# Router logits taken from the residual during the third aggregation, and eight expert weight halves split by GpSimd through DRAM

## The chip, the cores and the metric

The kernel runs on one core of one Trainium2 chip. The core has five engines that each work through their own list of instructions and meet at semaphores: TensorE (PE) multiplies, VectorE (DVE) and ScalarE (ACT) do element-wise work, GpSimd (POOL) does element-wise work and indirect transfers, and SyncE (SP) issues transfers. The metric is the device time of one execution in microseconds; lower is better.

## The reference

The input is 2500 nodes with 256 features and a list of 42500 edges. What is computed, cut to what matters here (`LN` is layer norm without gain):

```python
xn = LN(x)
h0 = xn
for l in 0, 1, 2:                     # edge convolution: mean over a node's edges
    h[l+1] = relu(mean_over_edges(concat(h[l][dst], h[l][src] - h[l][dst]) @ W[l] + b[l]))
r = x + concat(h0, h1, h2, h3) @ Wf + bf + mix(xn)          # the residual
t = LN(r)
logits = t @ Wr + br                  # 256 -> 8 experts, the best two are taken
y = sum over the two experts of weight_e * (gelu(LN(t) * g_e + b_e) @ W1_e + b1_e) @ W2_e + b2_e
out = r + y
```

(the gelu is taken between the two products of an expert). W1 and W2 of an expert are 256 x 1024 and 1024 x 256.

## The kernel before

All products run in 16-bit parts: a 32-bit number is held as a high part and a low part (`_hi`, `_lo`), and a product is three 16-bit matmuls (the helper `three`, lines 1229 to 1231). Splitting a weight half of an expert (`ew_raw[i]`, 128 partitions x 2048 numbers, 1 MB; i = 2e for W1 and 2e + 1 for W2, sixteen in all) takes one ScalarE instruction for the high part (`high_weights`, line 1130) and one VectorE instruction for the low part (`low_weights`, line 749).

Nodes are held in 20 tiles of 128 (NT), or 5 chunks of 512 (NC; the last has 452). The order of work is written out by hand for each engine, and semaphores tie the engines together. From the first third of the run on:

- **Three layers of aggregation** (l = 0, 1, 2). In each, TensorE first makes 20 tiles of the neighbours' messages (not in layer 0, where an earlier stage did it); ScalarE and VectorE take them out of PSUM (`g_high`, `g_out`). Then for each chunk TensorE does `own` (12 matmuls) and `neighbours` (line 1435, 80 matmuls over the 20 source tiles `s_`), ScalarE takes the own part out of PSUM (line 1143), GpSimd masks it (line 472), and VectorE and ScalarE build the new features (`new_h`: line 771 `mean`, line 777 `pre`, line 1148, line 781). PSUM banks alternate between chunks, so a chunk's `new_h` may come late by most of a chunk, except that VectorE's `g_out` of the next layer stands behind `new_h` of the last chunk.
- In layer 2, after chunks 2 and 3, ScalarE and VectorE also split weight halves 0 to 5 (`SPLIT_AFTER`), whose raw data SP loads as the adjacency `at` comes free, chunk by chunk.
- **The last product** (`f3`): 20 tiles; VectorE adds each to the residual `acc` (line 797) and takes its statistics (lines 800, 803). `acc` already holds everything of the residual but h3 @ Wf3 since the start of layer 2.
- **A barrier** of all five engines. SP comes to it after it has issued the last five raw loads, which wait for `f3`.
- **The router**: standard deviations (two rounds between ScalarE and VectorE), the second norm `xn2` (8 tiles on VectorE, 12 on ScalarE, line 1168), then for ten pairs of tiles four transposes on TensorE (line 1479), a copy out of PSUM by ScalarE (line 1177), and four 32-bit matmuls with `wr` (line 1485). Meanwhile ScalarE and VectorE split halves 6 to 14.
- **The sorting**: VectorE takes the best two of each row (from line 826), ranks them with three matmuls, and builds the list of which node stands in which slot of which block of 128 (up to line 907; half 15 is split in between, at line 891). SP writes `acc` to `ysum` and `xn2` to `xrows` in DRAM in that time.
- **The experts**: GpSimd gathers rows of `xrows` (line 488) for 44 blocks, and TensorE, bound by its 96 matmuls a block, works until the end; GpSimd adds the results to `ysum`, and SP copies it out.

## Time and profile before

| | us |
|---|---|
| median of 3 runs | 924.16 (923.45 to 926.72) |
| the profiled execution, its own time | 924.95 |
| its span, first to last instruction | 923.2 |
| TensorE busy | 799.4 (87%) |
| VectorE busy | 546.9 (59%) |
| ScalarE busy | 387.5 (42%) |
| GpSimd busy | 192.0 (21%) |
| granted TensorE clock, mean | 0.938 of 2.4 GHz |

A share of busy time is a mean over stages with different limits, and a stretch in which TensorE idles is also one in which its clock may fall. The timeline and the chain of waits tell which engine a stage hangs on.

### The profile page before, as it was taken

The page shows a single profiled execution, that of the slowest core. Times are in us where ns is not written, and L with a number is a line of the kernel's source. Part 1 is how long each engine was busy: PE and PEld are TensorE (multiplying, and loading weights), DVE is VectorE, ACT ScalarE, POOL GpSimd, SP SyncE. Part 2 cuts the span into 40 slices and gives each one's busy share as a digit, 9 for nine tenths or more (in the row PEclk, how much of TensorE's full clock was granted, in tenths as well). Part 3 has the DMA queues.
Part 4 walks back from the last instruction along what each step waited for, and adds up shares of the span by engine and source line. Part 5 has one row for each costly group of instructions (what it writes and reads, how often), then busy time and mean ns, then how long its engine had stood idle before and what let it go on. Part 6 is the DMA issues. An engine that isn't in the chain of part 4 may idle for free.

```text
span 923.2 us, 19397 instructions
## 1 busy us (share of the span) xinstructions
PE 799.4 (87%) x6517; PEld 538.8 (58%) x6518; DVE 546.9 (59%) x1002; ACT 387.5 (42%) x888; POOL 192.0 (21%) x182
## 2 busy tenths in 40 slices
PE   0589967999899999999999999473699999999991
PEld 0455554564344544444444446472699999999980
DVE  6889986761841351111511248598577777777760
ACT  1568867541021121110211132660466666666660
POOL 4401210000011001110000011100254444444431
PEclk9999969999999999999999999655799999999996
DMA  9100000000000000000001353841132333222324
GB/s 292 32 1 1 2 1 1 2 1 2 1 0 0 1 0 1 0 0 1 0 1 45 124 193 138 310 152 45 30 46 45 48 49 51 46 45 45 47 38 125
DMA packets 32269, 45.27 MB, mean 49 GB/s; under 512 B 3285, under 2 KB 28165, under 8 KB 32037
## 3 DMA queue, kind: packets, MB, share of 16 engines
q1 hardware_dynamic: 22936, 32.45, 10.3%
q0 software_dynamic: 8768, 12.20, 8.2%
q8 instruction: 25, 0.41, 0.2%
q10 hardware_dynamic: 524, 0.10, 0.1%
q14 instruction: 16, 0.12, 0.0%
...
## 4 chain that ended last, share of the span: by engine, by line
PE 73%; DVE 16%; ACT 5%; issue 2%; DMA 1%; SPq 1%; POOL 0%; POOLq 0%; DVEq 0%; ACTq 0%
PE ps L1435 26%; PE ps L1229 13%; PE ps L1230 13%; PE ps L1231 13%; DVE mem L638 3%; DVE mem L758 2%; PE ps L1485 2%; DVE mem L654 1%; DVE mem L640 1%; PE ps L1266 1%; DVE mem L645 1%; PE ps L1508 1%; PE ps L1479 1%; ACT mem L1054 1%; DVE mem L582 1%
## 5 line engine op out<-in xcount | busy, mean ns | idle before, releaser
L1229 PE MATMUL ps<-mem 128*128 128x128 f16 (+3 forms) x1376 | 328.6, 264 | 10.8 <-DVE mem L756 3.9
L1230 PE MATMUL ps<-mem 128*128 128x128 f16 (+3 forms) x1376 | 330.6, 265 | 0.0
L1231 PE MATMUL ps<-mem 128*128 128x128 f16 (+3 forms) x1376 | 330.2, 264 | 0.0
L1435 PE MATMUL ps<-mem 128*128 (+2 forms) x1200 | 255.4, 374 | 1.1 <-DVE mem L524 1.1
L1435 PEld LDWEIGHTS ps<-mem 128*128 128x128 f16 x1200 | 117.3, 98 | 136.5 <-ACT mem L1054 1.2
L1229 PEld LDWEIGHTS ps<-mem 128*128 128x128 f16 (+1 forms) x1376 | 135.0, 98 | 42.4 <-issue 7.8
L1231 PEld LDWEIGHTS ps<-mem 128*128 128x128 f16 (+1 forms) x1376 | 135.2, 98 | 31.8
L1230 PEld LDWEIGHTS ps<-mem 128*128 128x128 f16 (+1 forms) x1376 | 135.0, 98 | 28.8
L1203 ACT ACTIVATE mem<-ps,mem 128x128 f32<-128x128 f32 x352 | 101.1, 382 | 86.2 <-PE ps L1231 86.2
L771 DVE TENSOR_TENSOR mem<-ps,mem 128x512 f32 (+2 forms) x30 | 19.0, 674 | 188.0 <-PE ps L1435 187.2
L472 POOL TENSOR_TENSOR mem<-mem 128x512 f32<-128x512 f32 (+1 forms) x30 | 38.0, 1286 | 392.2 <-ACT mem L1143 285.1
L1148 ACT ACTIVATE mem<-mem 128x512 f32 (+2 forms) x30 | 18.1, 620 | 229.7 <-DVE mem L777 229.7
L495 POOL DMA_INDIRECT ysum<-mem x44 | 69.9, 1588 | 125.7 <-ACT mem L1192 120.9
L938 DVE TENSOR_TENSOR mem<-mem 128x1024 f16<-128x1024 f32 x44 | 55.6, 1264 | 30.5 <-ACT mem L1208 30.5
L1054 ACT ACTIVATE mem<-ps 128x320 f16<-128x320 f32 x160 | 63.0, 434 | 15.2 <-PE ps L1266 13.3
L934 DVE COPY mem<-mem 128x4096 f16 x44 | 54.0, 1227 | 25.7 <-issue 25.7
L1266 PE MATMUL ps<-mem 128*128 128x80 f16 x640 | 45.7, 205 | 19.9 <-ACT mem L1054 17.0
L488 POOL DMA_INDIRECT mem<-xrows,mem x44 | 46.2, 1050 | 79.2 <-DVE mem L907 58.3
L1266 PEld LDWEIGHTS ps<-mem 128*128 128x128 f16 x640 | 36.1, 101 | 43.5 <-ACT mem L1054 19.3
L638 DVE TENSOR_TENSOR mem<-mem 128x2048 f16<-128x2048 f16 x40 | 54.2, 1355 | 6.0 <-PE ps L1266 4.2
L1114 ACT ACTIVATE mem<-ps 128x256 f32 (+1 forms) x60 | 22.8, 383 | 58.7 <-PE ps L1231 32.2
L1208 ACT ACTIVATE mem<-mem 128x1024 f16<-128x1024 f32 x44 | 46.5, 1057 | 1.4
...
## 6 DMA issues: line engine op xcount, KB each, us to landing
...
```

Of the source, the lines that this page charges most:

```text
L495: pool.indirect_dma_start(out=ysum, out_offset=bass.IndirectOffsetOnAxis(ap=y_row[:, b:b + 1], axis=0), in_=y_out[:, b % 2], in_offset=Non ...
L638: v.tensor_tensor(src_hot[b % 2], iota_p.rearrange("p (o n) j -> p o n j", o=1).to_broadcast([P, BG // 2, P, 2]), lo_b.to_broadcast([P, BG ...
L934: v.tensor_copy(w1_now[:, u].rearrange("p s k h -> p (s k h)"), mem[:, bass.ds(e * EWN + W1_HI, 2 * KD * H)]).then_inc(S("e_w1"), 1)
L938: v.tensor_tensor(h_lo[:, u], hf[:, u], h_hi[:, u], ALU.subtract).then_inc(S("e_lo"), 1)
L1054: a.activation(at[:, c * NT:(c + 1) * NT, o:o + UNIT * GW].rearrange("p s (g d) -> p s g d", d=GW), ps[:, 6 + u % 2, 0:UNIT * KEYS].rearra ...
L1203: ins = a.activation(hf[:, u, j], ps[:, 2 * u + j // 4, (j % 4) * P:(j % 4 + 1) * P], ACT.Gelu, bias=cols[:, bass.ds(KH * e + j, 1)], scal ...
L1208: a.activation(h_hi[:, u], hf[:, u], ACT.Copy).then_inc(S("e_hi"), 1)
L1229: pe.matmul(out_, w_hi, x_hi, start=first, stop=False)
L1230: pe.matmul(out_, w_hi, x_lo, start=False, stop=False)
L1231: return pe.matmul(out_, w_lo, x_hi, start=False, stop=last)
L1266: ins = pe.matmul(ps[:, 6 + u % 2, i * KEYS:(i + 1) * KEYS], src_hot[b % 2][:, k, :, j], key_hot[b % 2][:, k, :, j], start=True, stop=True)
L1435: ins = pe.matmul(ps[:, bass.ds(2 * (c % 2) + f, 1), 0:n], g_[:, s_, f * P:(f + 1) * P], at[:, bass.ds(c * NT + s_, 1), 0:n], start=s_ == ...
```

## The change

The stage with transposes and 32-bit matmuls behind the barrier is removed. A row's logits are those of the residual itself with centred router weights, divided by the row's deviation. So they can be summed from two parts: one from `acc` as it stands in layer 2, one from h3. TensorE does the first during the aggregation of layer 2 (chunks 1 to 3, five groups of four tiles: eight transposes at source tile 3 or 11, sixteen small 16-bit matmuls at source tile 7 or 15, with a copy by ScalarE and a subtraction by VectorE between); chunk 0 holds the preparation of the router weights. The second part is eight more columns of the last product (`D + NE` instead of `D`), which ScalarE copies out (`l_late`).

The weight halves 8 to 15 are no longer split by ScalarE and VectorE. In layers 0 and 1 GpSimd splits them in 32 pieces of 128 x 512 (three instructions a piece), SP loads each piece and writes its two parts to a new DRAM tensor `wsplit`, and SP loads the finished 2 MB of each expert back, two experts ahead of the barrier and two behind it, ahead of `ysum` and `xrows` in its queue. Halves 6 and 7 join the ones that are split after chunk 3. VectorE does no tile of the second norm any more; ScalarE does all 20. ScalarE's tables are loaded ahead.

```diff
-Y_DVE = 8
-SPLIT_AFTER = ((), (), (0, 1), (2, 3, 4, 5))
+SPLIT_AFTER = ((), (), (0, 1), (2, 3, 4, 5, 6, 7))
 IN_LAYER = sum(len(p) for p in SPLIT_AFTER)
-BESIDE = 2 * NE - IN_LAYER - 9
-EARLY = 9
+L_PARTS = {1: (0, 1), 2: (2, 3), 3: (4,)}
...
+PIECE = 512
+NPIECE = 4 * (2 * NE - IN_LAYER)
+NFIRST = 8
+PIECES_IN = {(0, 1): range(0, 3), (0, 2): range(3, 6), (0, 3): range(6, NFIRST)}
+PIECES_IN.update({(1, c): range(NFIRST + 5 * c, min(NFIRST + 5 * c + 5, NPIECE)) for c in range(NC)})
...
+    def piece_in(p):
+        i, q = IN_LAYER + p // 4, p % 4
         e, w = divmod(i, 2)
-        if i < RAW_IN_AT:
-            sp.wait_ge(S("agg"), 2 * NC + -(-(8192 * i + 12288 + 8192) // (AT_B // NC)))
-        if i == RAW_IN_AT:
-            sp.wait_ge(S("f3"), NT)
+        raw = piece(p)[0]
+        if p:
+            sp.wait_ge(S("pieces"), p if p <= NFIRST else p - 1)
+        if p == NFIRST + 1:
+            sp.wait_ge(S(f"piece_out{(NFIRST - 1) % 2}"), 32 * ((NFIRST - 1) // 2 + 1))
+        rows = (I["L0_ffn_W1"], I["L0_ffn_W2"])[w][e].rearrange("(k p) n -> p k n", p=P)
+        if w == 0:
+            o = (q % 2) * PIECE
+            sp.dma_start(raw, rows[:, q // 2, o:o + PIECE]).then_inc(S(f"piece_in{p % 2}"), 16)
+        else:
+            sp.dma_start(raw.rearrange("p (k n) -> p k n", n=D), rows[:, 2 * q:2 * q + 2, :]).then_inc(S(f"piece_in{p % 2}"), 16)
+
+    def piece_out(p):
+        i, q = IN_LAYER + p // 4, p % 4
+        e, w = divmod(i, 2)
+        sp.wait_ge(S("pieces"), p + 1)
+        for h, part in enumerate(piece(p)[1:]):
+            o = 4096 * w + 2048 * h + PIECE * q
+            sp.dma_start(wsplit[e - NE // 2, :, o:o + PIECE], part).then_inc(S(f"piece_out{p % 2}"), 16)
+
+    sp.wait_ge(S("agg"), 1)
+    for p in range(NPIECE + 1):
+        if p > NFIRST and p < NPIECE:
+            piece_in(p)
+        if p:
+            piece_out(p - 1)
+        if p <= NFIRST:
+            piece_in(p)
+
+    for i in range(IN_LAYER):
+        e, w = divmod(i, 2)
+        sp.wait_ge(S("agg"), 2 * NC + -(-(8192 * i + 12288 + 8192) // (AT_B // NC)))
         src = (I["L0_ffn_W1"], I["L0_ffn_W2"])[w][e].rearrange("(k p) n -> p k n", p=P)
         sp.dma_start(ew_raw[i].rearrange("p (k n) -> p k n", k=(KD, KH)[w]), src).then_inc(S(f"ew_in{e}"), 16)
...
+    for u in range(2):
+        sp.wait_ge(S(f"piece_out{u}"), 32 * (NPIECE // 2))
+    for e in range(NE // 2, NE):
+        if e == NE // 2:
+            sp.wait_ge(S("ew_lo"), IN_LAYER)
+        if e == NE // 2 + 1:
+            sp.wait_ge(S("agg"), 3 * NC)
+        if e == NE // 2 + 2:
+            barrier(sp)
+            sp.wait_ge(S("f3"), NT)
+        sp.dma_start(mem[:, e * EWN:(e + 1) * EWN], wsplit[e - NE // 2]).then_inc(S("w_late"), 16)
...
+        sp.wait_ge(S("y"), 4 * (q + 1))
...
+            for p in PIECES_IN.get((l, c), ()):
+                raw, hi, lo = piece(p)
+                pool.wait_ge(S(f"piece_in{p % 2}"), 16 * (p // 2 + 1))
+                if 0 < p < NFIRST:
+                    pool.wait_ge(S(f"piece_out{(p - 1) % 2}"), 32 * ((p - 1) // 2 + 1))
+                if p >= NFIRST + 2:
+                    pool.wait_ge(S(f"piece_out{p % 2}"), 32 * (p // 2))
+                pool.tensor_scalar(hi, raw, WS, None, ALU.mult).then_inc(S("piece_hi"), 1)
+                pool.wait_ge(S("piece_hi"), 2 * p + 1)
+                pool.tensor_scalar(raw, raw, WS, None, ALU.mult).then_inc(S("piece_hi"), 1)
+                pool.wait_ge(S("piece_hi"), 2 * p + 2)
+                pool.tensor_tensor(lo, raw, hi, ALU.subtract).then_inc(S("pieces"), 1)
...
+        if l == 2:
+            for u in range(2):
+                v.wait_ge(S(f"piece_out{u}"), 32 * (NPIECE // 2))
+            v.tensor_tensor(wf3_f, wf3_hi, wf3_lo, ALU.add).then_inc(S("router_dve"), 1)
...
+            for i in L_PARTS.get(c, ()):
+                v.wait_ge(S("accT_in"), i + 1)
+                v.tensor_tensor(accT_lo.rearrange("p (b n) -> p b n", n=512), ps[:, 4 + 2 * (c % 2):6 + 2 * (c % 2), :], accT_hi.rearrange("p (b n) -> p b n", n=512), ALU.subtract).then_inc(S("accT_lo"), 1)
+                v.wait_ge(S("l_sum"), i + 1)
+                sums = ps[:, 4 + 2 * (c % 2), 0:8 * NE].rearrange("p (t h e) -> p t h e", h=2, e=NE)
+                step(v.tensor_copy(l_early[:, 4 * i:4 * i + 4, :], sums[:, :, 0]))
+                v.tensor_tensor(l_early[:, 4 * i:4 * i + 4, :], sums[:, :, 1], l_early[:, 4 * i:4 * i + 4, :], ALU.add).then_inc(S("l_early"), 1)
...
+    v.wait_ge(S("l_late"), NT)
+    v.tensor_tensor(logit, l_early, l_late, ALU.add)
...
-    for t in range(Y_DVE):
-        v.tensor_scalar(xn2[:, t, :], acc[:, t, :], mv[:, t, 0:1], rs[:, t:t + 1], ALU.subtract, ALU.mult).then_inc(S("y_first"), 1)
-    for i in range(IN_LAYER, IN_LAYER + EARLY):
-        low_weights(i)
-    v.wait_ge(S("logits"), NT // 2)
...
-        if c < BESIDE:
-            low_weights(IN_LAYER + EARLY + c)
...
-    for i in range(IN_LAYER + EARLY + BESIDE, 2 * NE):
-        low_weights(i)
+    v.wait_ge(S("w_late"), 16 * (NE // 2))
...
+            for i in L_PARTS.get(c, ()):
+                a.wait_ge(S("accT"), i + 1)
+                if i:
+                    a.wait_ge(S("l_sum"), i)
+                a.activation(accT_hi.rearrange("p (b n) -> p b n", n=512), ps[:, 4 + 2 * (c % 2):6 + 2 * (c % 2), :], ACT.Copy).then_inc(S("accT_in"), 1)
...
+    for t in range(NT):
+        a.wait_ge(S("f3_acc"), t + 5)
+        a.activation(l_late[:, t, :], ps[:, BANK[t % 4], D:D + NE], ACT.Copy).then_inc(S("l_late"), 1)
...
-    for h in range(NT // 2):
-        if h:
-            high_weights(IN_LAYER + h - 1)
-        a.wait_ge(S("yT"), h + 1)
-        if h >= 2:
-            a.wait_ge(S("logits"), h - 1)
-        a.activation(yT[:, h % 2], ps[:, h % 2, :].rearrange("p (k n) -> p k n", n=P), ACT.Copy).then_inc(S("yT_in"), 1)
-
+    for t in range(8):
+        second_norm(t)
...
+        def router_weights(c):
+            pe.wait_ge(S("wr_in"), 32)
+            pe.wait_ge(S("own"), 2 * NC * l + 2)
+            for k in range(KD):
+                ins = pe.matmul(ps[:, 4, 0:NE], ones, wr[:, k], start=k == 0, stop=k == KD - 1)
+            ins.then_inc(S("router_pe"), 1)
+            pe.wait_ge(S("router_dve"), 1)
+            for k in range(KD):
+                for q in range(KD):
+                    ins = pe.transpose(ps[:, 5, k * D + q * P:k * D + (q + 1) * P], wf3_f[:, q, k * P:(k + 1) * P], ident)
+            ins.then_inc(S("router_pe"), 1)
+
+        def last_to_logits(c):
+            pe.wait_ge(S("router_act"), 1)
+            pe.wait_ge(S("router_dve"), 2)
+            for q in range(KD):
+                for k in range(KD):
+                    ins = pe.matmul(ps[:, 4, NE + q * NE:NE + (q + 1) * NE], wf3T[:, k, q * P:(q + 1) * P], wrc[:, k], start=k == 0, stop=k == KD - 1)
+            ins.then_inc(S("router_pe"), 1)
+
+        def turn_residual(c, i):
+            pe.wait_ge(S("own"), 2 * (NC * l + c) + 2)
+            pe.wait_ge(S("l_early"), i) if i else None
+            for u in range(8):
+                t, k = 4 * i + u // KD, u % KD
+                ins = pe.transpose(ps[:, 4 + 2 * (c % 2) + u // 4, (u % 4) * P:(u % 4 + 1) * P], acc[:, t, k * P:(k + 1) * P], ident)
+            ins.then_inc(S("accT"), 1)
+
+        def logits(c, i):
+            pe.wait_ge(S("accT_lo"), i + 1)
+            pe.wait_ge(S("router_dve"), 3)
+            for u in range(8):
+                t, k = u // KD, u % KD
+                sums, turned = ps[:, 4 + 2 * (c % 2), 2 * t * NE:2 * (t + 1) * NE], slice(u * P, (u + 1) * P)
+                pe.matmul(sums, accT_hi[:, turned], wr2[:, k], start=k == 0, stop=False)
+                ins = pe.matmul(sums[:, 0:NE], accT_lo[:, turned], wr2[:, k, 0:NE], start=False, stop=k == KD - 1)
+            ins.then_inc(S("l_sum"), 1)
+
+        def early_logits(c, s_):
+            if c == 0 and s_ == 8:
+                router_weights(c)
+            if c == 0 and s_ == 14:
+                last_to_logits(c)
+            for q, i in enumerate(L_PARTS.get(c, ())):
+                if s_ == 3 + 8 * q:
+                    turn_residual(c, i)
+                if s_ == 7 + 8 * q:
+                    logits(c, i)
...
-            ins = three(ps[:, BANK[t % 4], 0:D], ht_hi[:, k, n], ht_lo[:, k, n], wf3_hi[:, k], wf3_lo[:, k], k == 0, k == KD - 1)
+            ins = three(ps[:, BANK[t % 4], 0:D + NE], ht_hi[:, k, n], ht_lo[:, k, n], wf3x_hi[:, k], wf3x_lo[:, k], k == 0, k == KD - 1)
...
-    for h in range(NT // 2 + 1):
-        if h < NT // 2:
-            if 2 * h < Y_DVE:
-                pe.wait_ge(S("y_first"), 2 * h + 2)
-            else:
-                pe.wait_ge(S("y"), 2 * h + 2 - Y_DVE)
-            if h >= 2:
-                pe.wait_ge(S("yT_in"), h - 1)
-            for i in range(2 * KD):
-                t, k = 2 * h + i // KD, i % KD
-                ins = pe.transpose(ps[:, h % 2, i * P:(i + 1) * P], xn2[:, t, k * P:(k + 1) * P], ident)
-            ins.then_inc(S("yT"), 1)
-        if h:
-            pe.wait_ge(S("yT_in"), h)
-            for i in range(2 * KD):
-                t, k = 2 * (h - 1) + i // KD, i % KD
-                ins = pe.matmul(ps[:, 2, t * NE:(t + 1) * NE], yT[:, (h - 1) % 2, i], wr[:, k], start=k == 0, stop=k == KD - 1)
-            ins.then_inc(S("logits"), 1)```

**TensorE in layer 2.** Before, chunks 0 to 3 are a loop; this is the start of the neighbour matmuls (line 1435) of one pass, behind the last matmul of `own`:

```order
L1231 MATMUL ps<-mem 128x512
L1435 ISA [waits g_lo]
L1435 REGISTER_ALU
L1435 MATMUL ps<-mem 128x512 x2
L1435 ISA
L1435 MATMUL ps<-mem 128x512 x2
L1435 ISA
L1435 MATMUL ps<-mem 128x512 x4
```

Now the chunks are written out; this is the same place in chunk 1 (1327 is the old 1231, 1586 the old 1435; 1554 turns the residual, 1563 and 1564 are the logits):

```order
L1327 MATMUL ps<-mem 128x512
L1586 MATMUL ps<-mem 128x512 [waits g_lo]
L1586 MATMUL ps<-mem 128x512 x11
L1554 MATMUL ps<-mem 128x128 [waits own]
L1554 MATMUL ps<-mem 128x128 x7
L1586 MATMUL ps<-mem 128x512 x16
L1563 MATMUL ps<-mem 128x16 [waits router_dve,accT_lo]
L1564 MATMUL ps<-mem 128x8
```

Two waits that were not there now stand in TensorE's list inside a chunk: one for ScalarE's `own` of the same chunk, one for VectorE's low part of the turned residual.

**GpSimd in layer 0.** Before, it does nothing but mask the own parts of the chunks; this is the end of the loop over layers:

```order
L472 TENSOR_TENSOR mem<-mem 128x512 [waits own]
L471 REGISTER_ALU
L472 TENSOR_TENSOR mem<-mem 128x452 [waits own]
L471 REGISTER_ALU
L472 TENSOR_TENSOR mem<-mem 128x452 [waits own]
L467 REGISTER_ALU
L467 COMPARE_AND_BRANCH
```

Now (524 is the old 472) three instructions a piece stand between the masks of two chunks; here the masks up to chunk 1 of layer 0 and the first piece behind them:

```order
L524 TENSOR_TENSOR mem<-mem 128x512 [waits own] x3
L532 TENSOR_SCALAR mem<-mem 128x512 [waits piece_in0]
L534 TENSOR_SCALAR mem<-mem 128x512 [waits piece_hi]
L536 TENSOR_TENSOR mem<-mem 128x512 [waits piece_hi]
L532 TENSOR_SCALAR mem<-mem 128x512 [waits piece_out0,piece_in1]
```

The mask of the next chunk stands behind these pieces and behind their transfers.

**SP around the barrier** (a wait for `phase` is the barrier). Before:

```order
L379 DMA mem<-L_ffn_W 128x8x256 [waits f3]
L379 DMA mem<-L_ffn_W 128x2x1024
L379 DMA mem<-L_ffn_W 128x8x256
L379 DMA mem<-L_ffn_W 128x2x1024
L379 DMA mem<-L_ffn_W 128x8x256
L383 DMA ysum<-mem 128x4x256 [waits phase]
L383 DMA ysum<-mem 128x4x256 x4
L384 DMA ysum<-mem 128x256
L390 DMA xrows<-mem 128x4x256 [waits y_first] x2
```

Now:

```order
L436 DMA mem<-wsplit 128x8192 [waits ew_lo,piece_out1,piece_out0]
L436 DMA mem<-wsplit 128x8192 [waits agg]
L436 DMA mem<-wsplit 128x8192 [waits f3,phase]
L436 DMA mem<-wsplit 128x8192
L439 DMA ysum<-mem 128x4x256 x5
L440 DMA ysum<-mem 128x256
L443 DMA xrows<-mem 128x4x256 [waits y] x5
L445 DMA mem<-L_ffn_b 128x2048
```

SP's barrier no longer stands behind the loads that wait for `f3`, and two transfers of 2 MB now stand between the barrier and `ysum`.

## Rows read from the trace of the kernel before

**Rows 1.** The page's row of granted TensorE clock, 40 slices of 23.1 us

```profile
PEclk9999969999999999999999999655799999999996
```

**Rows 2.** Timeline of DVE and ACT around the barrier: start us, us, instruction, [idle before]

```profile
567.65 0.75 DVE L797 SCALAR_TENSOR_TENSOR mem<-ps,mem 128x256 f32<-128x256 f32 x2
...
581.99 0.29 DVE L803 BATCH_NORM_AGGREGATE mem<-mem 128x2 f32<-128x6 f32 x2
...
584.67 0.31 ACT L1162 ACTIVATE mem<-mem 128x20 f32<-128x20 f32 x1 [1.02 <-SPq L312]
...
586.69 0.18 DVE L815 SCALAR_TENSOR_TENSOR mem<-mem 128x20 f32<-128x20 f32 x1
```

**Rows 3.** Timeline of the router and the sorting, to the first gather

```profile
617.41 1.46 DVE L826 MAX8 mem<-mem 128x8 f32<-128x8 f32 x20
...
632.63 2.28 DVE L749 SCALAR_TENSOR_TENSOR mem<-mem 128x2048 f16<-128x2048 f32 x1
...
645.21 0.21 DVE L907 SCALAR_TENSOR_TENSOR mem<-mem 128x47 uint32<-128x47 f32 x1
646.20 0.99 POOL L488 DMA_INDIRECT mem<-xrows,mem  x1 [58.26 <-DVE mem L907]
```

**Rows 4.** Timeline of layer 2, chunks 3 and 4: PE, ACT, DVE

```profile
529.20 17.43 PE L1435 MATMUL ps<-mem 128*128 x80
...
533.47 1.25 ACT L1143 ACTIVATE mem<-ps,mem 128x512 f32<-128x512 f32 x2
...
564.22 1.16 DVE L771 TENSOR_TENSOR mem<-ps,mem 128x452 f32<-128x452 f32 x2 [3.09 <-PE ps L1435]
```

**Rows 5.** Timeline of PE, small and 32-bit matmuls elsewhere in the run

```profile
14.74 0.70 PE L1238 MATMUL ps<-mem 128*128 128x5 f16 x21 [14.74 <-DVE mem L558]
...
46.99 0.60 PE L1326 MATMUL ps<-mem 128*128 128x128 f32 x4
47.43 0.38 PE L1229 MATMUL ps<-mem 128*128 128x512 f16 x1
...
139.32 0.95 PE L1355 MATMUL ps<-mem 128*128 128x1 f32 x8
```

**Rows 6.** Groups by line of POOL: busy us, mean ns | idle before

```profile
L472 POOL TENSOR_TENSOR mem<-mem 128x512 f32<-128x512 f32 x24 | 29.6, 1252 | 336.9 <-ACT mem L1143 229.8 <-DVE mem L756 107.1
L458 POOL TENSOR_TENSOR mem<-mem 128x512 f16<-128x512 f32 x11 | 13.0, 1184 | 74.3 <-ACT mem L1049 74.3
...
L453 POOL TENSOR_TENSOR mem<-mem 128x512 f32<-128x512 f32 x3 | 4.7, 1590 | 1.9 <-DVE mem L621 1.9
...
L404 POOL MEMSET mem<- 128x512 f32 x1 | 0.5, 524 | 0.3 <-POOLq L1575 0.3
```

**Rows 7.** Transfers, page part 6: size, median us from issue to landing

```profile
mem<-dpair SPq DMA_DIRECT2D x1, 167.0 KB, 2.3
```

**Rows 8.** Timeline of SP: the issue of b2 (start us, us)

```profile
634.94 0.34 SPq L393 DMA_DIRECT2D mem<-L_ffn_b  x1
```

**Rows 9.** Two windows: PE, PEld, DVE, ACT, POOL busy, clock, DMA share, GB/s

```profile
580.00:610.00 30.00, 18.50 (x89) 18.12 (x90) 20.29 (x32) 25.00 (x31) 3.18 (x9) 0.55 1.01 354
610.00:620.00 10.00, 6.65 (x33) 6.56 (x32) 9.69 (x41) 5.67 (x5) 0.00 (x0) 0.50 0.01 3
```

**Rows 10.** Timeline of POOL's masks and DVE's `pre` in layers 0 and 1

```profile
260.48 2.31 POOL L472 TENSOR_TENSOR mem<-mem 128x512 f32<-128x512 f32 x2 [18.29 <-ACT mem L1143]
...
302.49 1.28 DVE L777 TENSOR_TENSOR mem<-mem 128x512 f32<-128x512 f32 x2
...
319.53 1.16 DVE L777 TENSOR_TENSOR mem<-mem 128x452 f32<-128x452 f32 x2
...
347.95 2.27 POOL L472 TENSOR_TENSOR mem<-mem 128x512 f32<-128x512 f32 x2 [40.63 <-ACT mem L1143]
...
442.42 1.16 DVE L777 TENSOR_TENSOR mem<-mem 128x452 f32<-128x452 f32 x2
```

**Rows 11.** Timeline of POOL in layer 2, the mask of chunk 3

```profile
534.21 4.39 POOL L472 TENSOR_TENSOR mem<-mem 128x512 f32<-128x512 f32 x2 [21.19 <-ACT mem L1143]
```

More of the change, by code:

```diff
@@ L466, in _ @@
             pool.wait_ge(S("rcnt"), NC)
-            with pool.Fori(0, 3) as l:
+            for l in range(3):
                 for c in range(NC):
@@ L811, in _ @@
             v.tensor_tensor(var2, var2, rstd, ALU.mult).then_inc(S("stats"), 1)
+            step(v.scalar_tensor_tensor(logit, logit, 1.0 / WS, rstd.rearrange("p (t o) -> p t o", o=1).to_broadcast([P, NT, NE]), ALU.mult, ALU.mult))
+            v.wait_ge(S("wr_in"), 32)
+            step(v.tensor_tensor(logit, logit, br.rearrange("p (o e) -> p o e", o=1).to_broadcast([P, NT, NE]), ALU.add))
             v.wait_ge(S("std"), 3)
@@ L1422, in own @@
                     pe.wait_ge(S("h_lo"), 2 * (NC * l + c) + 2)
+                    if l == 2 and c == 2:
+                        pe.wait_ge(S("router_dve"), 4)
+                    if l == 2 and c > 2:
+                        pe.wait_ge(S("l_early"), L_PARTS[c - 2][-1] + 1)
                     for f in range(2):
@@ L1432, in neighbours @@
                     for s_ in range(NT):
+                        if l == 2:
+                            early_logits(c, s_)
                         for f in range(2):
@@ L1448, in _ @@
                     pe.wait_ge(S("rcnt"), NC)
-                with pe.Fori(1 if l == 0 else 0, NC - 1) as c:
-                    own(c, 512)
-                    neighbours(c, 512)
+                if l < 2:
+                    with pe.Fori(1 if l == 0 else 0, NC - 1) as c:
+                        own(c, 512)
+                        neighbours(c, 512)
+                else:
+                    for c in range(NC - 1):
+                        own(c, 512)
+                        neighbours(c, 512)
                 own(NC - 1, LASTC)
```

58 lines of the change are left out of this document (41 added, 17 removed).

## Prediction

> **What bounds the kernel now.** I read the page's rows of 40 slices first, then the timeline around the stage that the change touches, then TensorE's timeline inside layer 2. The reader is to see three stages. Up to the end of the last product TensorE hardly waits: a chunk of layer 2 is 80 matmuls in 17.4 us behind 12 of `own`, with nothing between [rows 4]. From slice 26 on the granted clock falls [rows 1]: that is the stretch between the barrier and the experts, where TensorE mostly waits at the low level (0.50 of 2.4 GHz, 1.2 GHz) [rows 9]. From there to the end the experts are bound by TensorE, and nothing in that stage is edited. So the time moves by what layer 2 grows, and by how much earlier the first gather can start.
>
> Before, VectorE is through with the last product at 581.99 + 0.29 = 582.28, the barrier opens only for SP, and ScalarE starts its first root at 584.67 [rows 2]. The statistics are ready at 586.87 [rows 2]; then comes the stage that is removed, and the search for the best two starts at 617.41 [rows 3]. The list of rows is ready at 645.42, and the first gather goes out at 646.20 [rows 3].
>
> **The change part by part.**
>
> *Layer 2, more work for TensorE.* Nothing covers it, since TensorE has no gap there. A 32-bit 128 x 128 transpose costs at most 0.15 (0.60 for 4), and by the start of the next matmul (47.43 - 46.99 for four) 0.11 each [rows 5]; I take 0.11. A 16-bit matmul with few columns costs 0.70 / 21 = 0.033 [rows 5]; for 16 columns with a new weight load I take 0.04. A 32-bit one with few columns costs 0.95 / 8 = 0.12 [rows 5]. So the preparation in chunk 0 is 4 transposes and 6 small 32-bit matmuls, 0.44 + 0.7 = 1.1 us, and a group is 8 x 0.11 + 16 x 0.04 = 1.5 us, five of them 7.6 us.
>
> *The two new waits.* Between the turn and the logits of a group stand four source tiles, 16 matmuls of 0.216 = 3.5 us. ScalarE's copy of 1024 columns and VectorE's subtraction are each about twice the 128 x 512 forms (1.25 / 2 = 0.63 for ScalarE in [rows 4]; VectorE's 452 columns 0.58), so 1.2 and 1.2 and about 0.4 of handing over: 2.8 us. That fits, as long as both engines are free. For ScalarE's `own` it doesn't in chunk 3: it stands behind the copies of two weight halves and ends at 533.47 + 1.25 = 534.72, while TensorE comes to source tile 3 at 529.20 + 12 x 0.216 = 531.8 (17.43 / 80 is 0.218) [rows 4]. That is a stall of 2.9 us. Layer 2 grows by 1.1 + 7.6 + 2.9 = **11.6 us**.
>
> *Two more halves after chunk 3.* VectorE was idle for 3.09 us before chunk 4's `mean` [rows 4]; two halves at 2.28 [rows 3] take 4.6, so `new_h` comes 1.5 late, and a little more since ScalarE's last `own` and GpSimd's mask are pushed back too: I take **2.0 us**. All of it reaches the end of the last product, which is VectorE's pace: 582.28 - 567.65 = 14.63 us for 20 tiles, 0.73 a tile, begun when `new_h` ends [rows 2]. Eight more columns make a tile of TensorE's six matmuls 6 x 264 / 2.4 = 0.66 us, still under 0.73: nothing. ScalarE's copies of eight columns hide behind the same pace.
>
> *The barrier.* SP isn't late to it any more: it opens 0.2 after VectorE instead of at 584.6, **-2.2 us**. So ScalarE's first root comes at 584.67 + 11.6 + 2.0 - 2.2 = 596.1.
>
> *The router.* The way from the first root to the statistics stays 586.87 - 584.67 = 2.2 us [rows 2]; two small operations on the logits add 0.5. The search starts at 598.8 instead of 617.41, **-18.6**. (The stage that goes took 30.5 us between 586.87 and 617.41.) Half 15 goes out of the sorting, -2.3 with its step [rows 3]. The list is ready at 645.42 - 18.6 - 2.3 = **624.5**.
>
> *What the gather waits for besides.* `xrows` must be in DRAM. Behind the barrier at 595.9 SP's queue now holds 2 x 2.10 MB of finished weights, 2.75 MB of `ysum`, 2.62 MB of `xrows`: 9.57 MB. The same kind of burst ran at 354 GB/s with the engines at a share of 1.01 from 580 to 610, and was over then [rows 9]: 27.0 us, and 2.3 for the last to land [rows 7], **625.3**. ScalarE is done with its 20 tiles before 612, so it doesn't hold the writes. Queue and sorting are ready within 1 us of each other; whichever is last, the first gather goes out at about 625.8 instead of 646.2, -20.4. The load of b2 (1 MB), which lay hidden before [rows 8], now shares the engines with the first gathers: +0.7.
>
> By the Trainium skill (DMA: Bandwidth & Descriptors, Bandwidth) a 16 MB load reaches 425 GB/s. An estimate from that page's figure, 9.57 MB in 22.5 us, would have the queue ready 4 us before the sorting. The row of this kernel, 354, was taken with the same `ysum` and `xrows` in the burst. The gather would come 0.8 us earlier by the page than by the row.
>
> *GpSimd in layers 0 and 1.* A piece is one two-input operation, 1.18 with a 16-bit result, and two one-input operations, which the trace doesn't show. From below they cost the 0.52 of a memset of that size, from above the 1.18 to 1.59 of the two-input ones [rows 6]. I take 1.0 each, between the two: 3.5 us with 0.3 of waits, bounds 2.5 to 4.3. In layer 1 the buffers are double: two pieces take a wait, three issues of 0.34 [rows 8], a landing of 2.3 [rows 7] and a piece, 0.1 + 1.0 + 2.3 + 3.5 = 6.9, so 3.5 each, bounds 3.0 to 4.3. The mask of chunk 4 stands behind 20 pieces: from 350.2 [rows 10], with four masks of 2.3 and about 5 lost to VectorE's operations, it ends at 350.2 + 20 x 3.5 + 9 + 5 = 434 and is wanted at 442.4 [rows 10]. It holds up to 3.9 us a piece. In layer 0 the buffer is single, a piece takes 6.9 (bounds 5.9 to 7.7): from 260.48 + 2.31 = 262.8, the end of chunk 1's mask [rows 10], come three pieces (the first already loaded), a mask and three, a mask and two, a mask: 17.3 + 2.3 + 20.7 + 2.3 + 13.8 + 2.3, less the landings that pass beside the masks (some 2 us twice), ends chunk 4's mask at 262.8 + 54.7 = 317.5, wanted at 319.53; chunk 3's comes about 1 late for 302.49 [rows 10]. So nothing is lost, but layer 0 has only 2 us of slack. TensorE's list isn't touched until its next messages need `new_h`, about 2 us later.
>
> A rule of the Trainium skill speaks against this part. First the row: the two masks of chunk 3 in layer 2, which run beside a weight half on VectorE, take 4.39 us instead of 2 x 1.25 [rows 11, 6]. GPSIMD Engine Reference (Specifications) says that GpSimd's port is shared with VectorE and contended by its operations with two SBUF inputs; the row agrees. In layers 0 and 1 VectorE runs such operations for 2.6 us a chunk, which is why 5 us stand in the sum for GpSimd; VectorE's own are not longer in that row's stretch.
>
> **The sum**: against the profiled execution's own time, 924.95 - 20.4 + 0.7 = **905.2**; that execution is 0.8 over the median of the runs shown, so 905.
>
> **Rivals.**
> 1. *GpSimd is late at the end of layers 0 and 1.* For it: 2 us of slack in layer 0, and a price taken between far bounds. At the upper bound layer 1 is late by 20 x (4.3 - 3.9) = 8, layer 0 by about 6: 905 + 5 to 14, so 910 to 919.
> 2. *The queue holds the gathers.* For it: the finished weights are 16 KB runs from DRAM, a shape that the trace doesn't have. At 290 GB/s 33 us instead of 27: 911.
> 3. *The groups cost more.* With 0.1 for a small matmul (the 16-bit load alone may be the pace) +5, and if ScalarE or VectorE answer 1 us late in each group, +5 more: 910 to 915.
> 4. *Slower than before: GpSimd sets the pace of layer 1.* The whole gain of 19.7 is gone when 20 x (p - 3.9) and the layer 0 part together pass it, at a piece of p = 4.6 to 4.9 us. At 5.2 it is 26 and 10 more: 940. Against it: it needs one-input operations slower than the slowest two-input one of 1.59, or a landing of 4 us or more.
> 5. *No change*: a wait inside a chunk of several us in each group, as in chunk 3, 5 x 3 = 15, and 2 of rival 1: 922.
>
> **How the numbers follow.** What I forecast has a chance of 0.55, rival 1 0.17, rival 2 0.08, rival 3 0.10, rival 4 0.06, rival 5 0.04. The forecast's own range is 900 to 909: 16 matmuls at 0.03, or a stall in chunk 3 that isn't there, give 4 less. To leave out no more than 2 in 10 the range must take in rivals 2 and 3 and most of rival 1, and leaves out 4 and 5: 899 to 915. A measurement of this kernel tells about 0.5% (4.6 us) from no change. All of the forecast and rivals 1 to 3 but their upper end are faster by more: 0.88. Within 0.5%: rival 5 and the end of 1 and 4, 0.05. Slower: 0.07.
>
> **What would show it.** GpSimd's pieces of 3.5 us, done before 450; the last `pre` of layers 0 and 1 within 1 us of before relative to its chunk. Chunks 1 and 2 of layer 2 longer by 3 us, chunk 3 by 4.5 with a wait for ScalarE's `own`. The barrier opening for VectorE or ScalarE at 596. The search at 599, the first gather at 625 to 626, with `xrows` landing beside it. From the first gather to the end as before, 277 us. Wrong it would be by a gap of TensorE at the start of layers 1 or 2 (rival 1 or 4), a gather that waits for `xrows` after 628 (rival 2), or chunks 1 and 2 longer by 5 us (rival 3).

## The result, and the profile after

| | before | after |
|---|---|---|
| median of 17 runs each | 923.8 us | 917.4 us |
| after over before | | 0.9925 (0.9909 to 0.994) |
| the profiled execution, its own time | 924.95 | 915.33 |
| its span | 923.2 | 913.6 |

The gain is 6.5 us where 19 were predicted. To find the rest, the two traces are laid beside each other. The unchanged stages ahead of the aggregation end at different times in different profiled executions (from 211.9 to 219.0 us in those of this study), so every time below is counted from T0, the start of TensorE's first neighbour matmuls in layer 0. Timelines of PE of before and of after:

```profile
215.07 17.43 PE L1435 MATMUL ps<-mem 128*128 128x512 f16 x80 [1.06 <-DVE mem L524]
```

```profile
211.88 17.43 PE L1586 MATMUL ps<-mem 128*128 128x512 f16 x80 [1.06 <-DVE mem L588]
```

| event, us from T0 | before | after | stage grew by | predicted |
|---|---|---|---|---|
| GpSimd's first mask of layer 1 | 132.9 | 141.0 | +8.1 | 0 |
| GpSimd's first mask of layer 2 | 255.5 | 270.2 | +6.6 | 0 |
| ScalarE's first root | 369.6 | 396.9 | +12.5 | +11.4 |
| first gather | 431.1 | 425.8 | -32.6 | -31.8 |
| end of the span | 708.1 | 701.7 | -1.1 | +0.7 |

(The masks of before stand at 347.95 [rows 10] and 470.59, the root at 584.67 [rows 2], the gather at 646.20 [rows 3].) The stages that the change is about came out within 2 us of their terms. All of the miss is in the two layers ahead of them, 14.7 us, where the prediction had nothing.

**The end of layer 1.** GpSimd's timeline of after, the end of the pieces of chunk 3 and the mask of chunk 4 (532 and 534 are the one-input operations, 536 the two-input one, 524 the mask):

```profile
444.17 1.15 POOL L536 TENSOR_TENSOR mem<-mem 128x512 f16<-128x512 f32 x1
445.29 1.49 POOL L532 TENSOR_SCALAR mem<-mem 128x512 f16<-128x512 f32 x1
446.86 1.49 POOL L534 TENSOR_SCALAR mem<-mem 128x512 f32<-128x512 f32 x1
448.43 1.16 POOL L536 TENSOR_TENSOR mem<-mem 128x512 f16<-128x512 f32 x1
449.54 2.04 POOL L524 TENSOR_TENSOR mem<-mem 128x452 f32<-128x452 f32 x2
```

A piece has no wait inside it and takes 448.43 - 444.17 = 4.26 us. VectorE's timeline at that place shows who waits: `mean` (859) is done in time, `pre` (865) stands 3.23 us for GpSimd, and the first message of layer 2 is taken out behind it (587, 588):

```profile
446.29 1.17 DVE L859 TENSOR_TENSOR mem<-ps,mem 128x452 f32<-128x452 f32 x2 [12.08 <-PE ps L1586]
450.69 2.33 DVE L865 TENSOR_TENSOR mem<-mem 128x452 f32<-128x452 f32 x2 [3.23 <-POOL mem L524]
452.95 1.65 DVE L869 SCALAR_TENSOR_TENSOR mem<-mem 128x452 f16<-128x452 f32 x2
454.51 0.41 DVE L587 SCALAR_TENSOR_TENSOR mem<-ps,mem 128x256 f32 x1
```

And TensorE, which has made four messages and needs a free bank:

```profile
451.06 0.38 PE L1327 MATMUL ps<-mem 128*128 128x512 f16 x1
455.42 0.61 PE L1325 MATMUL ps<-mem 128*128 128x512 f16 x1 [3.98 <-DVE mem L588]
455.82 0.63 PE L1326 MATMUL ps<-mem 128*128 128x512 f16 x1
456.24 0.63 PE L1327 MATMUL ps<-mem 128*128 128x512 f16 x1
...
460.43 0.38 PE L1325 MATMUL ps<-mem 128*128 128x512 f16 x1
460.64 0.38 PE L1326 MATMUL ps<-mem 128*128 128x512 f16 x1
```

Behind the gap of 3.98 us the matmuls start every 0.43 us instead of every 0.216: TensorE is at its lower level, 1.2 GHz (the granted clock from 455.4 to 459.8 is 0.50), and comes back to 2.4 only at about 460.2. Eleven matmuls at 0.21 more each are 2.3 us, so the gap costs 6.3, nearly all of the 6.6 in the table.

**The end of layer 0.** There is one buffer, and each piece also waits for its own load (timeline of POOL, the last two pieces ahead of chunk 3's mask):

```profile
292.19 1.49 POOL L532 TENSOR_SCALAR mem<-mem 128x512 f16<-128x512 f32 x1 [3.64 <-DMA mem<-L_ffn_W]
...
300.16 1.49 POOL L532 TENSOR_SCALAR mem<-mem 128x512 f16<-128x512 f32 x1 [3.67 <-DMA mem<-L_ffn_W]
...
304.42 2.26 POOL L524 TENSOR_TENSOR mem<-mem 128x512 f32<-128x512 f32 x2
```

A piece takes 300.16 - 292.19 = 8.0 us, not 6.9: 0.8 of the difference is GpSimd's arithmetic (4.26 instead of 3.5), 0.3 the wait for the load (3.7 instead of 3.4). The last mask ends 111.2 us from T0 (321.05 + 2.04), where `pre` of before began at 104.5 (319.53, [rows 10]), and the same chain follows on VectorE and TensorE:

```profile
322.19 1.92 DVE L865 TENSOR_TENSOR mem<-mem 128x452 f32<-128x452 f32 x2 [5.75 <-POOL mem L524]
```

```profile
326.22 0.61 PE L1325 MATMUL ps<-mem 128*128 128x512 f16 x1 [5.80 <-DVE mem L588]
```

5.8 us of gap and ten matmuls at the lower level (granted clock 0.50 from 326.2 to 330.2), 2.1, are 7.9 of the 8.1.

**Layer 2** went about as the sum had it. ScalarE's high part of `h3` marks the end of a chunk. Before, the ends of chunks 0 to 3 are 19.86 us apart; these are the ends of chunks 1 and 2 (timeline of ACT):

```profile
508.87 1.23 ACT L1148 ACTIVATE mem<-mem 128x512 f16<-128x512 f32 x2 [17.47 <-DVE mem L777]
...
528.73 1.23 ACT L1148 ACTIVATE mem<-mem 128x512 f16<-128x512 f32 x2 [17.47 <-DVE mem L777]
```

After, the ends of chunks 0 to 4 (1247 is the old 1148, 1240 the own part):

```profile
502.18 1.23 ACT L1247 ACTIVATE mem<-mem 128x512 f16<-128x512 f32 x2 [6.93 <-DVE mem L865]
...
524.58 1.23 ACT L1247 ACTIVATE mem<-mem 128x512 f16<-128x512 f32 x2 [9.07 <-DVE mem L865]
...
546.99 1.23 ACT L1247 ACTIVATE mem<-mem 128x512 f16<-128x512 f32 x2 [9.07 <-DVE mem L865]
551.72 1.25 ACT L1240 ACTIVATE mem<-ps,mem 128x512 f32<-128x512 f32 x2
...
572.54 1.23 ACT L1247 ACTIVATE mem<-mem 128x512 f16<-128x512 f32 x2 [16.49 <-DVE mem L865]
...
592.30 1.12 ACT L1247 ACTIVATE mem<-mem 128x452 f16<-128x452 f32 x2 [4.16 <-DVE mem L865]
```

Chunks 1 and 2 take 22.4, which is 2.54 more for two groups, 1.27 a group. Chunk 3 takes 25.55, 5.7 more for one group. `own` starts 4.7 us behind the high part (551.72 - 546.99) instead of the 1.1 of chunks 1 and 2, since two weight halves stand between, and TensorE shows the wait (timeline of PE):

```profile
553.02 1.97 PE L1554 MATMUL ps<-mem 128*128 128x128 f32 x8 [2.81 <-ACT mem L1240]
```

2.81 against the 2.9 of the prediction; but here the clock falls behind it too (the eight transposes take 1.97 instead of the 1.04 of chunk 1), and the stall costs 5.7 - 1.3 = 4.4.

**Barrier to gather.** The timelines of ACT, DVE and POOL, and the window of 30 us behind the barrier (columns as in [rows 9]):

```profile
608.73 0.31 ACT L1264 ACTIVATE mem<-mem 128x20 f32<-128x20 f32 x1 [0.82 <-DVEq L329]
...
611.05 1.45 DVE L911 MAX8 mem<-mem 128x8 f32<-128x8 f32 x20
...
636.71 0.21 DVE L990 SCALAR_TENSOR_TENSOR mem<-mem 128x47 uint32<-128x47 f32 x1
...
637.69 1.04 POOL L552 DMA_INDIRECT mem<-xrows,mem  x1 [25.77 <-DMA xrows<-mem]
```

```profile
608.00:638.00 30.00, 8.80 (x46) 6.63 (x46) 25.33 (x137) 12.06 (x24) 3.41 (x10) 0.54 0.96 349
```

The search starts 2.3 behind the root (2.7 predicted), the list is ready 25.9 later (25.7 predicted), and the queue ran at 349 GB/s (354 taken). The gather goes out 0.77 behind the list, which is ready at 636.92; before it was 0.78 behind the list of 645.42 [rows 3], with `xrows` long landed. So although the profile names the DMA, as the last to come of two, it costs nothing that can be seen. These lines answer to [rows 2, 3, 9].

### The profile page after: what moved, and what is told of

The parts are those of the page before. It is cut to its first block, busy times and chain, and to the rows that moved or that the text cites. A ratio compares the mean times of both kernels' runs of the same rounds, so it can differ in the third digit from the quotient of the medians.

```text
span 913.6 us, 19512 instructions
## 1 busy us (share of the span) xinstructions
PE 787.9 (86%) x6533; PEld 524.1 (57%) x6534; DVE 545.4 (60%) x1009; ACT 381.2 (42%) x905; POOL 326.4 (36%) x278
## 4 chain that ended last, share of the span: by engine, by line
PE 51%; DVE 17%; POOL 15%; ACT 5%; DMA 4%; SPq 3%; issue 3%; POOLq 0%; ACTq 0%; DVEq 0%
PE ps L1325 12%; PE ps L1326 12%; PE ps L1327 12%; PE ps L1586 9%; POOL mem L532 5%; POOL mem L534 5%; POOL mem L536 4%; DVE mem L702 3%; DMA mem<-L_ffn_W 2%; DVE mem L822 2%; SPq L439 2%; DVE mem L718 1%; POOL mem L524 1%; DVE mem L704 1%; DVE mem L813 1%
## 5 line engine op out<-in xcount | busy, mean ns | idle before, releaser
L1325 PE MATMUL ps<-mem 128*128 128x128 f16 (+4 forms) x1376 | 331.6, 266 | 22.8 <-DVE mem L588 9.8
L1326 PE MATMUL ps<-mem 128*128 128x128 f16 (+4 forms) x1376 | 333.4, 266 | 0.0
L1327 PE MATMUL ps<-mem 128*128 128x128 f16 (+4 forms) x1376 | 332.8, 266 | 0.0
L1586 PE MATMUL ps<-mem 128*128 (+2 forms) x1200 | 257.9, 374 | 1.1 <-DVE mem L588 1.1
L1586 PEld LDWEIGHTS ps<-mem 128*128 128x128 f16 x1200 | 117.2, 98 | 134.2 <-ACT mem L1136 1.2
L1325 PEld LDWEIGHTS ps<-mem 128*128 128x128 f16 (+1 forms) x1376 | 135.5, 98 | 56.1 <-issue 19.8
L1327 PEld LDWEIGHTS ps<-mem 128*128 128x128 f16 (+1 forms) x1376 | 135.9, 99 | 33.4 <-issue 2.6
L1326 PEld LDWEIGHTS ps<-mem 128*128 128x128 f16 (+1 forms) x1376 | 135.6, 99 | 29.8 <-issue 2.1
L524 POOL TENSOR_TENSOR mem<-mem 128x512 f32<-128x512 f32 (+1 forms) x30 | 37.6, 1272 | 262.6 <-ACT mem L1240 155.7
L1247 ACT ACTIVATE mem<-mem 128x512 f32 (+2 forms) x30 | 18.3, 620 | 213.0 <-DVE mem L865 213.0
L859 DVE TENSOR_TENSOR mem<-ps,mem 128x512 f32 (+2 forms) x30 | 19.0, 674 | 132.4 <-PE ps L1586 131.6
L552 POOL DMA_INDIRECT mem<-xrows,mem x44 | 46.3, 1051 | 47.5 <-DMA xrows<-mem 25.8
L532 POOL TENSOR_SCALAR mem<-mem 128x512 f16<-128x512 f32 x32 | 50.5, 1577 | 21.9 <-DMA mem<-L_ffn_W 21.8
L534 POOL TENSOR_SCALAR mem<-mem 128x512 f32<-128x512 f32 x32 | 47.9, 1498 | 2.7
```

What stands on the lines that cost most here:

```text
L532: pool.tensor_scalar(hi, raw, WS, None, ALU.mult).then_inc(S("piece_hi"), 1)
L534: pool.tensor_scalar(raw, raw, WS, None, ALU.mult).then_inc(S("piece_hi"), 1)
L1325: pe.matmul(out_, w_hi, x_hi, start=first, stop=False)
L1326: pe.matmul(out_, w_hi, x_lo, start=False, stop=False)
L1327: return pe.matmul(out_, w_lo, x_hi, start=False, stop=last)
L1586: ins = pe.matmul(ps[:, bass.ds(2 * (c % 2) + f, 1), 0:n], g_[:, s_, f * P:(f + 1) * P], at[:, bass.ds(c * NT + s_, 1), 0:n], start=s_ == ...
```

## The experiments

Each run was timed in five rounds beside the kernel before, whose median was 923.3 in the first four, 924.35 in the next four and 925.6 in the last two. These medians differ by up to 2.3 us, so a difference of times between two groups of runs is no better than that.

### Where the lateness comes from: GpSimd's arithmetic

The added lines cut every piece to 8 of its 512 columns:

```diff
+                        raw, hi, lo = raw[:, 0:8], hi[:, 0:8], lo[:, 0:8]
                         pool.tensor_scalar(hi, raw, WS, None, ALU.mult).then_inc(S("piece_hi"), 1)
```

> Each of the three instructions of a GpSimd piece works on 8 columns instead of 512 (the rest of the parts of halves 8 to 15 is left out); transfers, waits and order stay. Theory (GpSimd's arithmetic makes the ends of layers 0 and 1 late): TensorE's gaps of 5.8 us at 326.2 and 4.0 us at 451.4 and the stretches at the low clock behind them go, the first mask of layer 2 comes 14.7 us earlier against the run's start, and the time falls from 917.4 to 903. Rival (the transfers of the pieces, or what layer 2 itself holds, make it late): less than 4 us fall away, 913 or more.

904.2 us, ratio 0.9791 (0.9767 to 0.9816). No gap of TensorE at the ends of layers 0 and 1 is left; the first masks stand 133.7 and 256.4 us from T0, 13.9 earlier than in the changed kernel. The pieces' transfers alone cost nearly nothing (0.8 us in layer 0). With GpSimd in time the kernel takes the predicted 905.

The second run makes the same cut under `if p < NFIRST:`, so for the eight pieces of layer 0 alone.

> The same cut for the first eight pieces alone, those in layer 0. Theory (two separate losses, one at the end of each layer): the gap before layer 1 goes with what the low clock adds behind it, about 8 us, the one before layer 2 stays at 4.0: 909.5. Rival (GpSimd is one chain that is late as a whole, so what layer 0 gives back is lost again in layer 1): 915 to 917.

907.5 us, 0.9828 (0.9795 to 0.986). The first mask of layer 1 is back at 132.9 from T0, and the gap before layer 2 is as it was (timeline of PE):

```profile
449.46 0.60 PE L1327 MATMUL ps<-mem 128*128 128x512 f16 x1 [4.00 <-DVE mem L590]
```

So the two losses are separate: 8.1 in layer 0, and in layer 1 5.7 here, where the low stretch behind the gap is eight matmuls long instead of eleven.

### The price of the one-input operation

```diff
-                        pool.tensor_scalar(hi, raw, WS, None, ALU.mult).then_inc(S("piece_hi"), 1)
+                        pool.tensor_tensor(hi, raw, ws_c.to_broadcast([P, PIECE]), ALU.mult).then_inc(S("piece_hi"), 1)
...
-                        pool.tensor_scalar(raw, raw, WS, None, ALU.mult).then_inc(S("piece_hi"), 1)
+                        pool.tensor_tensor(raw, raw, ws_c.to_broadcast([P, PIECE]), ALU.mult).then_inc(S("piece_hi"), 1)
```

> The two multiplications by 64 of a piece are two-input operations with a 128 x 1 column of 64 repeated along the row, instead of operations with a constant. Nothing is left out. Theory (the price of the one-input operation, 1.49 us where 1.0 was taken, is the failed term): the form costs the 1.15 to 1.2 of the other two-input operations, a piece 3.6 instead of 4.26, a chunk of layer 1 20.7 instead of 24.1, its last mask comes on time, layer 0 is late by 1 or 2 instead of 6: 904 to 907. Rival (a repeated operand costs GpSimd as much as a constant or more): 1.5 us each, 917.

904.0 us, 0.9788 (0.9763 to 0.9813): 13.4 us by the medians, from one operation exchanged for another that computes the same. By the two ratios it is 12.7, and in the two traces the first gather comes 11.6 earlier from T0 (414.2 instead of 425.8). The groups of POOL, of the changed kernel first (busy us, mean ns | idle before), then of this run:

```profile
L532 POOL TENSOR_SCALAR mem<-mem 128x512 f16<-128x512 f32 x32 | 50.5, 1577 | 21.9 <-DMA mem<-L_ffn_W 21.8
L534 POOL TENSOR_SCALAR mem<-mem 128x512 f32<-128x512 f32 x32 | 47.9, 1498 | 2.7
L536 POOL TENSOR_TENSOR mem<-mem 128x512 f16<-128x512 f32 x32 | 37.4, 1169 | 2.7
```

```profile
L538 POOL TENSOR_TENSOR mem<-mem 128x512 f16<-128x512 f32 x32 | 39.5, 1234 | 2.5
L536 POOL TENSOR_TENSOR mem<-mem 128x512 f32<-128x512 f32 x32 | 36.1, 1130 | 2.5
L534 POOL TENSOR_TENSOR mem<-mem 128x512 f16<-128x512 f32 x32 | 35.9, 1122 | 26.4 <-DMA mem<-L_ffn_W 26.3
```

1.12 to 1.23 for the two-input forms against 1.50 to 1.58. An undisturbed piece falls to 3.35 us, under the 3.9 that layer 1 holds by the prediction, and layer 1 is 1.2 us longer than before instead of 6.6. In layer 0 a piece takes 7.1 (289.50 to 296.63), the last mask ends 105.2 from T0 instead of 111.2, against 104.5 wanted, and the layer loses 0.8 (0.5 to 1.2 in the three later runs with these operations). The 1.2 that layer 1 still loses are not GpSimd's lateness: its last mask ends at 434.0, and `pre` starts at 440.19. VectorE's low part of the last chunk runs beside the pieces that stand behind the last mask and takes 2.66 us; in the first run, with GpSimd nearly idle, it takes 1.17. TensorE waits 1.07 for the first messages (timelines of DVE and PE of this run):

```profile
441.84 2.66 DVE L871 SCALAR_TENSOR_TENSOR mem<-mem 128x452 f16<-128x452 f32 x2
```

```profile
445.32 0.39 PE L1327 MATMUL ps<-mem 128*128 128x512 f16 x1 [1.07 <-DVE mem L590]
```

A piece at 0.7 us of arithmetic (the first run) and one at 3.35 give times that can't be told apart, one at 4.26 gives 12 to 13 more. So the cost is small below some piece and steep above it. Where it sets in lies between 3.35 and 4.26; no run stands between.

### The stall for `own` in chunk 3

```diff
-                        if s_ == 3 + 8 * q:
+                        if s_ == (11 if c == 3 else 3 + 8 * q):
                             turn_residual(c, i)
-                        if s_ == 7 + 8 * q:
+                        if s_ == (15 if c == 3 else 7 + 8 * q):
                             logits(c, i)
```

> The one group of chunk 3 of layer 2 is turned at source tile 11 and summed at 15 instead of 3 and 7. Theory (ScalarE's late own part makes TensorE wait 2.8 us, and its clock is low behind that): the wait goes, the transposes take 0.9 instead of 2.0 us, the time falls by 4: 913.4. Rival (the end of layer 2 is set by VectorE's and ScalarE's eight weight halves, not by TensorE, so the wait was free): within 1 us of 917.4.

913.2 us, 0.9876 (0.985 to 0.9902), 4.2 less than the changed kernel. Chunk 3 is 21.13 us long instead of 25.55. Together with the two-input multiplication:

> The two-input multiplications of the run with the 64 column and the late group of chunk 3 together, nothing left out. Theory (two independent losses on the one path): 904.0 - 4.2 = 899.8. Rival (with the one gone, the other is hidden): 904 to 906.

900.6 us, 0.9752 (0.9737 to 0.9767). The two losses add, nearly: 13.4 and 4.2 from 917.4 are 899.8.

The next run keeps the early group, with the two-input multiplication, and puts 13 matmuls into the wait:

```diff
+                            if c == 3:
+                                pe.wait_ge(S("l_early"), 4)
+                                for _ in range(13):
+                                    pe.matmul(ps[:, 4, :], g_hi[:, 0, 0:P], at[:, 3 * NT, :], start=True, stop=True)
                             turn_residual(c, i)
```

> As the run with the 64 column (904.0; the group of chunk 3 in its old place), but in chunk 3 TensorE fills its wait for ScalarE with 13 matmuls of 128x512 into a free PSUM bank, whose result nothing reads. Theory (of the 4.4 us that the early group costs, 2.8 are the wait and 1.6 the low clock behind it): the eight transposes take 0.9 instead of 2.0, the next sixteen matmuls 3.6 instead of 4.2, chunk 3 is 1.6 shorter: 902.4. Rival (the transposes are slow there because ScalarE and VectorE read the same memory, not for the clock): they still take 2.0, 904.

905.0 us, 0.9767 (0.9737 to 0.9798), which can't be told from 904.0. The trace shows what the time can't resolve. Timeline of PE with the wait open (1556 the transposes, 1588 the sixteen matmuls behind them), then with it filled (1579 the filler, 1592 the sixteen):

```profile
540.51 1.09 PE L1556 MATMUL ps<-mem 128*128 128x128 f32 x8 [2.81 <-ACT mem L1242]
541.44 5.30 PE L1588 MATMUL ps<-mem 128*128 128x512 f16 x16
```

```profile
541.04 2.97 PE L1579 MATMUL ps<-mem 128*128 128x512 f16 x13
544.02 1.09 PE L1556 MATMUL ps<-mem 128*128 128x128 f32 x8
544.95 3.62 PE L1592 MATMUL ps<-mem 128*128 128x512 f16 x16
```

The sixteen matmuls take 3.62 instead of 5.30, and chunk 3 is 1.7 shorter (24.16 against 25.85 between the high parts). My expectation had the transposes slow; here they were not, the low stretch came just behind them.

This looks like proof that filling the wait keeps the clock, but another trace weakens it. In the second run (the eight pieces of layer 0 cut) the wait is open and as long, and the clock stays at 2.4 GHz behind it (granted clock 1.00 from 546.2 to 550.6):

```profile
546.20 1.09 PE L1556 MATMUL ps<-mem 128*128 128x128 f32 x8 [2.82 <-ACT mem L1242]
547.13 3.62 PE L1588 MATMUL ps<-mem 128*128 128x512 f16 x16
```

Its chunk 3 is 24.17 us long, as with the filler. Of the four traces with the open wait, three have the low stretch (25.55, 25.64 and 25.85) and one has not. So the low stretch is worth up to 1.7 of the early group's cost, which is 3.0 without it (24.17 - 21.13) and 4.4 in the changed kernel. One trace does not show that the filler prevents it.

### What a group costs

Here the five groups are taken out on all three engines (`turn_residual`, `logits` and their answers), on the base of the run with both changes.

> As the run with both changes, but the five groups of layer 2 are left out on all engines (the residual is not turned, its logits are not summed; the preparation in chunk 0 and the eight columns of the last product stay, so the routing is another one). Theory (a group costs TensorE its transposes and small matmuls, 0.87 + 0.41 us, and its answers are hidden): 5 x 1.28 = 6.4 less than with both, 893.4. Rival (each group also costs a wait of 1 us or more): 888 or less. The experts' stage isn't compared, since its blocks may change; the first gather is: 6.4 earlier.

968.6 us: the routing is another one, with other blocks (from the first gather to the end 349.2 us instead of 276.5), and the time as a whole says nothing. From T0 to the last high part of layer 2 it is 357.0 us against 363.3 with the groups: 6.4 for five, 1.27 each, and nothing beside. Chunks 1 and 2 are 19.86 apart again. The first gather comes only 5.6 earlier from T0; where the other 0.8 went wasn't followed.

### The pieces on ScalarE and VectorE

```diff
+                            a.activation(hi, raw, ACT.Copy, scale=WS).then_inc(S("piece_hi"), 1)
...
+                        v.wait_ge(S("piece_hi"), p + 1)
+                        v.scalar_tensor_tensor(lo, raw, WS, hi, ALU.mult, ALU.subtract).then_inc(S("pieces"), 1)
...
-                        pool.tensor_scalar(hi, raw, WS, None, ALU.mult).then_inc(S("piece_hi"), 1)
```

> The pieces are split by ScalarE (high part, one instruction) and VectorE (low part, one instruction) in the same chunks of layers 0 and 1, behind ScalarE's own part and ahead of VectorE's mean; GpSimd only masks; the group of chunk 3 is late as before. Nothing is left out. Theory (both engines idle 12 us or more a chunk there, a piece takes each 0.65, and the 1.2 us that layer 1 still lost with the 64 column go): 898.6. Rival (a piece's transfers, one in flight in layer 0, make ScalarE late for the high part of h, TensorE waits at each chunk): 905 or more.

901.5 us (899.1 to 905.1), 0.976 (0.9737 to 0.9784): not to be told from the 900.6 of the run with both. From T0 the first gather comes at 406.2 instead of 408.7, so the stages of the theory did shrink by 2.5; its later T0 (216.1 against 213.7) takes that back.

> As the run with ScalarE and VectorE, but halves 6 and 7 are pieces too (40 pieces: three in each of chunks 1 to 4 of layer 0, six or five a chunk in layer 1; five experts are loaded back, three of them ahead of the barrier). Nothing is left out. Theory (the two more halves after chunk 3 make chunk 4's new features 2.4 us late): 898.6 - 2.4 = 896.2. Rival (they were hidden behind VectorE's pace in the last product, or the additional pieces don't fit into the chunks): 899 or more.

899.3 us (894.0 to 903.1), 0.9725 (0.9696 to 0.9754), by the time alone not to be told from the run before. Chunk 4 of layer 2 is 17.4 us instead of 19.8, the 2.4 expected. But the first mask of layer 1 stands 133.5 from T0 instead of 131.8: the third piece in the last chunk of layer 0 held ScalarE's high part. The last run moves it:

```diff
-        NFIRST = 12
+        NFIRST = 11
```

> As the run with forty pieces, but chunk 4 of layer 0 has two pieces instead of three, and layer 1 six in chunks 0 to 3 and five in chunk 4. Nothing is left out. Theory (with forty pieces the third piece in that chunk ended 1.7 us behind what TensorE's next messages allow): layer 1 begins 1.7 earlier against the start of layer 0; xrows, which the gather already waited for with forty pieces, moves with the barrier: 899.3 - 1.7 = 897.6. Rival (the piece only moves to layer 1 and is late there): 899 or more.

**896.5 us** (896.25 to 898.4), 0.9688 (0.9662 to 0.9715). The first mask of layer 1 is at 131.8 from T0, and the first gather at 403.4 instead of 405.1, the 1.7 expected; the interval of the ratio overlaps that of the run with forty pieces. This version beats both kernels: 29 us under the kernel before in the same rounds, and 21 under the changed kernel's 917.4, which comes from other rounds. In this expectation I had read the profile's releaser as a delay. The timelines of DVE and POOL name the DMA again, and the gather is 0.77 behind the list (618.37) as everywhere:

```profile
618.16 0.21 DVE L989 SCALAR_TENSOR_TENSOR mem<-mem 128x47 uint32<-128x47 f32 x1
```

```profile
619.14 0.99 POOL L543 DMA_INDIRECT mem<-xrows,mem  x1 [25.77 <-DMA xrows<-mem]
```

## Why the prediction was wrong, point by point

- **Layer 2, 11.6.** Right in sum, in part by luck, since its terms missed in both directions. The groups came to 5 x 1.27 = 6.4 instead of 7.6, since a small matmul starts every 0.025 us and not every 0.04 (16 take 0.4) and eight transposes take 0.87; the preparation is 0.83 + 0.81 = 1.6 instead of 1.1; the stall of 2.9 was 2.8 but cost 4.4 with the clock behind it. Together 12.4.
- **Two more halves, 2.0.** It was 2.4 by the chunk's length, and 2.4 again when the two halves were taken away.
- **Barrier, search, list, queue.** From root to first gather 29.0 us came for 29.7. Rival 2 is out (349 GB/s, and no gather late); so is rival 3, whose groups would have cost 5 or 10 more.
- **GpSimd in layers 0 and 1: the step that failed.** "from above the 1.18 to 1.59 of the two-input ones [rows 6]. I take 1.0 each, between the two". One measured 1.49 undisturbed, and 1.50 and 1.58 as means of the two, at the upper bound. The piece was then 4.26 instead of 3.5, which the prediction's bound of 4.3 held, and its limit of 3.9 for layer 1 was nearly right: with 4.26 the last mask of layer 1 ended 98.7 us behind the start of the first (451.58 - 352.90), 4.2 later than the 94.5 that `pre` of before allowed [rows 10], so by that sum 20 pieces fit at 4.05. What was wrong was to put the value in the middle of the bounds, and below that limit. A memset, which reads nothing, was a poor neighbour for an operation that reads and computes. The trace before had a nearer one that the prediction passed over, operations with a constant that read 128x128 numbers (timeline of POOL):

```profile
6.38 0.31 POOL L427 TENSOR_SCALAR_AFFINE_SELECT mem<-mem 128x128 f32<-128x128 f32 x1
```

  Four times that is 1.2, an estimate for 512 columns, and would have put a piece at 1.18 + 2 x 1.2 + 0.3 = 3.9, on the limit. In layer 0 the same term made 0.8 of the 1.1 us that each piece was over, the load the rest. Rival 1 is what happened. It had 0.17, its 910 to 919 hold the measured 917.4, and the range, which ended at 915, had cut off its upper part.
- **Rival 1's price was short.** It had 5 to 14 for both layers together; they cost 14.7, the upper end. GpSimd's lateness by itself would have been 5.8 and 4.0 us of gap, 9.8. The matmuls behind them, at 1.2 GHz, cost 4.4 more, a term that neither the sum nor a rival had. [rows 1] show the clock low only in slices in which TensorE idles for much of the time. The traces after show it behind single gaps inside a busy stretch too: behind those of 5.2 to 5.8 and of 4.0 us in every trace that has them, behind those of 2.8 in three of four.
- The b2 load beside the gathers, +0.7, doesn't show: from first gather to end it was 1.1 less than before. That was not followed.
